# Selective-scan block between two expert layers: decay exponentials in SBUF, three PSUM tiles for the input term, and a shifted side schedule

## The diff under test

The exponential now reads one PSUM tile pA and writes one of four SBUF tiles aS. The product with B is taken in place in one of three PSUM tiles pU, and the bS tiles are gone; the scan reads aS and pU. `replicate_dt` is issued three slots ahead, at the end of a slot (before: one ahead, at its start), and waits for the exponential before it instead of for a scan; `dA` runs two slots ahead (before: one) and waits for the scan that last read its aS tile. `replicate_dtu` stays two slots ahead and waits for the scan three before its own (before: for the product two before). In the side work, the first expert layer, its final sum, the norm and the projections' first steps move one slot earlier; the z branch, the weight transpose and TOP too, while the SiLU moves one slot later.

```diff
--- before.py
+++ after.py
@@ -134,7 +134,7 @@
         lo = [[sb(f"lo{h}{i}", [P, L], F32R) for i in range(2)] for h in range(HV)]
 
         stk = [[sb(f"stk{i}{h}", [P, 2, L], F32R) for h in range(HV)] for i in range(2)]
-        bS = [sb(f"bS{i}", [P, L]) for i in range(4)]
+        aS = [sb(f"aS{i}", [P, L]) for i in range(4)]
         hS = [sb(f"hS{i}", [P, L]) for i in range(4)]
         pS = [sb(f"pS{i}", [P, L]) for i in range(8)]
         yg = [sb(f"yg{h}", [P, L]) for h in range(HV)]
@@ -145,8 +145,8 @@
         nrm = xn["w"]
 
 
-        pA = [ps(f"pA{i}") for i in range(2)]
-        pU = [ps(f"pU{i}") for i in range(2)]
+        pA = ps("pA")
+        pU = [ps(f"pU{i}") for i in range(3)]
         pY = ps("pY")
         bank = {"w": ps("bank_w"), "x": ps("bank_x")}
         pAcc = ps("pAcc")
@@ -215,28 +215,29 @@
 
 
 
-        X_FIN, X_STACK = 11, 2
-        X_E = (1, 2, 4, 5, 6, 7, 8, 9, 10)
-        X_D = (2, 4, 5, 6, 7, 8, 9, 10, 11)
-
-        Y_LN, Y_NORM, Y_XM, Y_T = 11, 12, 13, 14
-        Y_TAP = ((15, 15, 15, 15), (16, 16, 16, 16))
-        Y_Z, Y_SILU, Y_XP = (15, 16), 16, 19
+        X_FIN, X_STACK = 10, 2
+        X_E = (0, 1, 2, 3, 4, 5, 6, 7, 8)
+        X_D = (1, 2, 3, 4, 5, 6, 7, 8, 9)
+
+        Y_LN, Y_NORM, Y_XM, Y_T = 10, 11, 12, 13
+        Y_TAP = ((14, 14, 14, 14), (15, 15, 15, 16))
+        Y_Z, Y_SILU, Y_XP = (14, 15), 17, 19
         Y_DT, Y_EX, Y_LG, Y_TM, Y_HI = (20, 21), 21, 22, 24, 25
         Y_DT2, Y_DTU, Y_SPLIT = (24, 24), (25, 26), (26, 27)
         Y_B, Y_C = 23, 24
 
         W_Y1, W_OUT, W_OT, W_R, W_MS, W_X2 = 2, 3, 4, 5, 5, 6
 
-        W_ST, W_NORM, W_T, W_SWT, W_FIN = 8, 8, 9, 19, 1
+        W_ST, W_NORM, W_T, W_SWT, W_FIN = 8, 8, 9, 18, 1
         W_E = (22, 23, 24, 25, 26, 27, 28, 29, 30)
         W_D = (23, 24, 25, 26, 27, 28, 29, 30, 31)
 
         G_LN, G_NORM, G_T, G_GATE, G_BIAS = 4, 5, 7, 8, 8
 
-        GATE, TOP, TOP_SQRT, TOP_END = 10, 15, 17, 18
+        GATE, TOP, TOP_SQRT, TOP_END = 10, 14, 17, 17
 
         Y0_SLOT, SUM_LAG = 19, 5
+        A_PE, A_ACT = 3, 2
 
         def flat(x):
             return x[:].rearrange("p a d -> p (a d)")
@@ -408,19 +409,21 @@
 
             def replicate_dt(n, k):
                 h, s, q = selected(k)
+                if k % (RG * CG) == 0:
+                    pe.wait_ge(stk_ok[h], n * 128 + 128)
                 g = n * NT + k
-                if later(g - 1):
-                    pe.wait_ge(h_ok, g - 1)
-                pe.matmul(pA[k % 2][:], rep_sel[:, s, :], stk[0][h][:, q, :], start=True, stop=True).then_inc(dtrep_ok, 1)
+                if later(g):
+                    pe.wait_ge(dA_ok, g)
+                pe.matmul(pA[:], rep_sel[:, s, :], stk[0][h][:, q, :], start=True, stop=True).then_inc(dtrep_ok, 1)
 
             def replicate_dtu(n, k):
                 h, s, q = selected(k)
                 if k % (RG * CG) == 0:
                     pe.wait_ge(stk_ok[h], n * 128 + 128)
                 g = n * NT + k
-                if later(g - 1):
-                    pe.wait_ge(b_ok, g - 1)
-                pe.matmul(pU[k % 2][:], rep_sel[:, s, :], stk[1][h][:, q, :], start=True, stop=True).then_inc(durep_ok, 1)
+                if later(g - 2):
+                    pe.wait_ge(h_ok, g - 2)
+                pe.matmul(pU[g % 3][:], rep_sel[:, s, :], stk[1][h][:, q, :], start=True, stop=True).then_inc(durep_ok, 1)
 
             def state_sum(n, G):
                 r = G % RG
@@ -543,12 +546,10 @@
                 for k in range(NT):
                     if k == 0 and n == 0:
                         replicate_dtu(n, 0)
+                        replicate_dt(n, 0)
                         replicate_dtu(n, 1)
-                        replicate_dt(n, 0)
-                    if k + 1 < NT:
-                        replicate_dt(n, k + 1)
-                    elif more(n):
-                        replicate_dt(n + 1, 0)
+                        replicate_dt(n, 1)
+                        replicate_dt(n, 2)
                     if k + 2 < NT:
                         replicate_dtu(n, k + 2)
                     elif more(n):
@@ -558,6 +559,10 @@
                     if k >= SUM_LAG and (k - SUM_LAG) % CG == 0:
                         state_sum(n, (k - SUM_LAG) // CG)
                     side_slot(k, n, p, parts)
+                    if k + A_PE < NT:
+                        replicate_dt(n, k + A_PE)
+                    elif more(n):
+                        replicate_dt(n + 1, k + A_PE - NT)
 
             def constants():
                 pe.wait_ge(loads_sp, 16 * N_SP)
@@ -577,8 +582,11 @@
                 act.activation(dst, tmp, ACT.Exp, scale=-0.5).then_inc(ok, 1)
 
             def dA(n, k):
-                act.wait_ge(dtrep_ok, n * NT + k + 1)
-                act.activation(pA[k % 2][:], pA[k % 2][:], ACT.Exp, scale=a_neg[:, k:k + 1]).then_inc(dA_ok, 1)
+                g = n * NT + k
+                act.wait_ge(dtrep_ok, g + 1)
+                if later(g - 3):
+                    act.wait_ge(h_ok, g - 3)
+                act.activation(aS[k % 4][:], pA[:], ACT.Exp, scale=a_neg[:, k:k + 1]).then_inc(dA_ok, 1)
 
             def layer_rstd(c, m):
                 act.wait_ge(stats_ok[c], m + 1)
@@ -733,10 +741,11 @@
                 for k in range(NT):
                     if k == 0 and n == 0:
                         dA(n, 0)
-                    if k + 1 < NT:
-                        dA(n, k + 1)
+                        dA(n, 1)
+                    if k + A_ACT < NT:
+                        dA(n, k + A_ACT)
                     elif more(n):
-                        dA(n + 1, 0)
+                        dA(n + 1, k + A_ACT - NT)
                     side_slot(k, n, p, parts)
 
             act.preload_act_table_set("natural_log_exp_and_others")
@@ -767,7 +776,7 @@
                     dve.wait_ge(B_ok, n + 1)
                 g = n * NT + k
                 dve.wait_ge(durep_ok, g + 1)
-                dve.tensor_tensor(bS[k % 4][:], pU[k % 2][:], Brep[p][:], ALU.mult).then_inc(b_ok, 1)
+                dve.tensor_tensor(pU[g % 3][:], pU[g % 3][:], Brep[p][:], ALU.mult).then_inc(b_ok, 1)
 
             def scan(n, k):
                 g = n * NT + k
@@ -775,7 +784,7 @@
                 dve.wait_ge(b_ok, g + 1)
                 if later(g - 3):
                     dve.wait_ge(p_ok, g - 3)
-                dve.tensor_tensor_scan(hS[k % 4][:], pA[k % 2][:], bS[k % 4][:], 0.0, ALU.mult, ALU.add).then_inc(h_ok, 1)
+                dve.tensor_tensor_scan(hS[k % 4][:], aS[k % 4][:], pU[g % 3][:], 0.0, ALU.mult, ALU.add).then_inc(h_ok, 1)
 
             def layer_stats(c, src, m):
                 for a in range(TT):
```

## The program it belongs to

```python
x = x + 0.5 * ffn(layernorm(x))      # 8 experts, top 2, relu^2, plus a shared expert
x = x + ssm(layernorm(x))
x = x + 0.5 * ffn(layernorm(x))

def ssm(x):                           # d_inner 256, 16 states per channel
    xb, z = split(rmsnorm(x) @ in_proj.T)
    u  = silu(causal_conv4(xb) + conv_b)
    dt_low, B, C = split(u @ x_proj.T)
    dt = softplus(dt_low @ dt_proj.T + dt_b);  A = -exp(A_log)
    # over tokens t, for each channel and state:
    #   h = exp(dt_t * A) * h + (dt_t * u_t) * B_t ;   y_t = sum over states of h * C_t
    y  = (y + u * D) * silu(z)
    return rmsnorm(y @ out_proj.T + residual)
```

## The kernel as it stood

| | before |
|---|---|
| median of 3 executions | 1019.83 us (1018.96 to 1023.27) |
| profiled execution, own time | 1022.07 us |
| its span | 1020.1 us |
| PE (TensorE matmul) busy | 761.7 us, 75% |
| DVE (VectorE) busy | 747.1 us, 73% |
| ACT (ScalarE) busy | 472.0 us, 46% |
| POOL (GpSimd) busy | 425.9 us, 42% |
| mean granted TensorE clock | 0.866 of full speed |

### One profiled run, no edit

The page is one execution under the profiler, slowest core; times in us unless marked ns, Lnnn a source line. Parts: engine busy times, 40 slices in busy tenths (PEclk is TensorE's granted clock), DMA queues, the critical chain, the costliest instruction groups (busy, mean ns, idle before and its releaser), DMA issues. The chain is left out here.

```text
span 1020.1 us, 8185 instructions
## 1 busy us (share of the span) xinstructions
PE 761.7 (75%) x2296; PEld 316.3 (31%) x2296; DVE 747.1 (73%) x1343; ACT 472.0 (46%) x860; POOL 425.9 (42%) x348
## 2 busy tenths in 40 slices
PE   1665487769778867987798977887789679766837
PEld 0231233224333333333333432343333233232312
DVE  1430488769868887888878995898678887898632
ACT  1225353535365544645465637553565346433312
POOL 0000542574336533564257433753365335755300
PEclk9986597759799988999789978997899879957958
DMA  4201400140023200440035003320233002302002
GB/s 130 93 1 52 123 1 0 52 124 1 1 104 115 52 1 12 136 122 1 0 115 155 1 1 115 104 51 1 73 97 91 1 0 84 93 1 83 12 17 76
DMA packets 32957, 58.37 MB, mean 57 GB/s; under 512 B 6064, under 2 KB 15504, under 8 KB 32912
## 3 DMA queue, kind: packets, MB, share of 16 engines
q1 hardware_dynamic: 31760, 56.15, 19.0%
q10 hardware_dynamic: 1152, 1.70, 0.5%
HBM read 38.70 MB, written 2.36 MB: 40 GB/s over the span
## 5 line engine op out<-in xcount | busy, mean ns | idle before, releaser
L1021 POOL TENSOR_TENSOR pS<-hS,Crep 128x512 f32<-128x512 f32 x256 | 326.7, 1279 | 411.8 <-DVE hS L778 411.2
L778 DVE TENSOR_TENSOR_SCAN hS<-pA,bS 128x512 f32<-128x512 f32 x256 | 310.6, 1214 | 60.5 <-ACT pA L581 60.4
L414 PE MATMUL pA<-stk,rep_sel 128*128 128x512 f32 x256 | 160.9, 629 | 115.2 <-DVE hS L778 115.0
L581 ACT ACTIVATE pA<-pA,a_neg 128x512 f32<-128x512 f32 x256 | 166.5, 651 | 67.1 <-PE pA L414 66.5
L770 DVE TENSOR_TENSOR bS<-pU,Brep 128x512 f32<-128x512 f32 x256 | 173.5, 678 | 31.3 <-PE pU L423 30.8
L618 ACT ACTIVATE hid<-tS 128x512 f32<-128x512 f32 x144 | 90.6, 629 | 158.5 <-DVE tS L890 157.9
L395 PE MATMUL pAcc<-hid,w2T 128*128 128x512 f32 x288 | 153.5, 615 | 11.0 <-ACT hid L618 10.8
L414 PEld LDWEIGHTS pA<-stk,rep_sel 128*128 128x128 f32 x256 | 54.0, 211 | 239.2 <-DVE hS L778 197.6
L423 PE MATMUL pU<-stk,rep_sel 128*128 128x512 f32 x256 | 113.5, 444 | 12.4 <-DMA stk<-lo 12.4
L431 PE MATMUL pY<-pS,sum_sel 128*32 128x512 f32 x512 | 79.5, 697 | 14.0 <-POOL pS L1021 14.0
L389 PE MATMUL bank_w<-xnT_w,w1T 128*128 128x512 f32 x144 | 82.0, 653 | 9.0 <-DVE tS L890 8.3
(11 more groups left out here) (141 smaller groups left out, 825.9 us busy)
## 6 DMA issues: line engine op xcount, KB each, us to landing
wbc<-w_dram SPq DMA_DIRECT2D x64, 512.0 KB, 4.9
stk<-lo SPq DMA_DIRECT2D x64, 128.0 KB, 2.3
stk<-hi_dt SPq DMA_DIRECT2D x32, 128.0 KB, 2.3
stk<-hi_du SPq DMA_DIRECT2D x32, 128.0 KB, 2.3
x_in<-in_x SPq DMA_DIRECT2D x8, 256.0 KB, 6.9
out<-x SPq DMA_DIRECT2D x8, 256.0 KB, 2.6
hS<-in_rep_sel ACTq DMA_DIRECT2D x2, 256.0 KB, 7.3
w1T<-in_w1T ACTq DMA_DIRECT2D x2, 256.0 KB, 8.8
```

Of the source, the lines that this page charges most:

```text
L414: pe.matmul(pA[k % 2][:], rep_sel[:, s, :], stk[0][h][:, q, :], start=True, stop=True).then_inc(dtrep_ok, 1)
L581: act.activation(pA[k % 2][:], pA[k % 2][:], ACT.Exp, scale=a_neg[:, k:k + 1]).then_inc(dA_ok, 1)
L778: dve.tensor_tensor_scan(hS[k % 4][:], pA[k % 2][:], bS[k % 4][:], 0.0, ALU.mult, ALU.add).then_inc(h_ok, 1)
L1021: pool.tensor_tensor(pS[k % 8][:], hS[k % 4][:], Crep[p][:], ALU.mult).then_inc(p_ok, 1)
```

## Measured

Run time went down by 3.4%.

The changed kernel took 986.36 us, median of 4 executions (980.7 to 987.49), against 1019.55 us before; ratio 0.9656, 95% interval 0.9612 to 0.9700. It is 3.4% faster. The profiled execution took 987.09 us, with a span of 985.1 us and a mean granted clock of 0.874 (0.866 before).

The account below looks back on a forecast made before the run. VectorE was taken to set the pace, its idle time being what could be won. 45 us of exponential waits won less 15 returning at TensorE gave 30 off 1020: 990 us, 8 times in 10 between 968 and 1011.

Parts of the forecast that it names:

- VectorE sets the pace and the gain is its idle time: Steady stretch: VectorE busy 95.5 of 113 us an iteration, TensorE 93.5; the time to win is VectorE's idle 17.5 us.
- With two exponentials ahead, 40 to 50 of the 60.4 us in which the scan waits for one are won: VectorE's scan waiting for ScalarE's exponential: each such wait loses one further slot's time, 2 to 3.5 us; 40 to 50 go.
- 15 us come back as waits for TensorE: VectorE's coupling to TensorE, nearly as busy: part of the freed time returns as waits there, taken as 15 us.
- The x1 update's wait of 15.1 us stays: VectorE's waits for TensorE's banks, 15.1 us among them, were to stay as they were.
- The slot moves are worth zero: Side work: experts one slot sooner fill free slot 3 and pack the iteration boundary; counted as zero.
- The product in PSUM in place could cost 0.25 us a slot: VectorE's products or TensorE's replications: 64 us lost over 256 slots against 30 gained, about 1054 us; slower given 0.08.

## Looking back

### Why the prediction was right in its time and wrong in its reasons

I had predicted 990 us (968 to 1011), faster with a chance of 0.86; measured were 986.36 us. The time is hit by luck: two errors cancelled. The main cause of the gain is the slot numbers of the side work, which I had counted as zero: with them alone the kernel took 971.08 us, 4.9% less than before. The new tiles and leads, to which I had given the whole gain, make the kernel slower: with them alone it took 1027.63 us, 0.7% more, and on top of the slot numbers they cost 1.5% (986 against 971 us). What I left out altogether is TensorE's granted clock, which falls to 0.50 of full speed (1.2 GHz instead of 2.4) in places that differ from kernel to kernel.

Step by step:

- *VectorE sets the pace and the gain is its idle time.* Held in the main. Its busy time is 741.9 against 747.1 us, and in three steady iterations its listed waits fell from 49.7 to 41.7 us while their length fell from 327.6 to 317.4. (I had called a stretch of 113 us one iteration; it is 109.2 us, with 17.6 us idle, so the 17.5 us stands.)
- *With two exponentials ahead, 40 to 50 of the 60.4 us in which the scan waits for one are won.* This step failed, in its consequence. The waits went, all 60.4 of them, but removing a wait for ScalarE is not a gain while VectorE needs something else from the same queue. In front of both stood the SiLU with its table loads, 4.5 us. With the new tiles alone VectorE passed the scan and stood 3.65 us for the square root of the routing weights, where it had stood 3.74 us for the exponential. In the changed kernel the SiLU is behind that square root, but TensorE, with one PSUM tile for dt, still waits behind the SiLU (below). The cross-check: with the exponentials one ahead instead of two, all else as changed, the scan waits 39.1 us again and the kernel takes 983.96 us, no more than with two. The Trainium skill (PSUM — Partial Sum Buffer, Engine vs sequencer instructions) says that ScalarE's queue is strictly first in, first out, and the trace agrees: the square root took 0.5 us and started at 621.96, right behind the exponential that came after the second table load.
- *15 us come back as waits for TensorE.* The kind was right, the size too small. From 90 us to 940 us before and 905 us after, VectorE's waits for the second expert layer's up projection grew from 14.1 to 40.2 us, those of the same instructions without a named releaser from 1.7 to 11.7, and those for the dtu replication from 30.8 to 44.6. That is 50 us, against the 15 in the sum, and most of the 60 that went.
- *The x1 update's wait of 15.1 us stays.* Wrong: it fell to 0.3 us. Before, the last down projection and the transpose of its result stood in the same slot 11, so the chain from TensorE over ScalarE's copy and back ran while VectorE stood 2.2 us in each iteration. The experts use the free slot 3 and end in slot 9, the transpose is in slot 10: the chain has a slot to run in. The wait stood at 6.6 us in three iterations in every kernel with the old expert slots and is gone or nearly gone in every one with the new.
- *The slot moves are worth zero.* Wrong, and the largest error. Two parts count. The SiLU one slot later, that one number alone, took the kernel to 999.08 us (2.2% less): VectorE had stood twice, 3.74 us for the exponential behind the SiLU and 2.38 us for TensorE, which then had the SiLU's output to project, and of the two one wait of 3.36 us is left. TensorE had stood 5.07 us behind the SiLU, and after it projected at a granted clock of 0.50, in 3.07 us; with the SiLU later it projected at 1.00, in 1.91 us, while the scan waited. How much of the gain is the order and how much the clock was not separated. The experts, norm, taps and routing one slot sooner, with the SiLU still directly behind its taps, took it to 991.25 us (2.9% less). Both remove the same wait of the product, so in three iterations they saved 9.8 and 9.5 us by themselves and 15.2 together. And not every move pays: with the SiLU later, the routing sooner without the taps sooner costs 1.5%, 1013.79 us against 999.08. There VectorE waits for the square root (7.3 us in three iterations) and, more, for an up projection (16.9 against 6.0 us), which ran at a granted clock of 0.50 instead of 1.00.
- *The product in PSUM in place could cost 0.25 us a slot.* It did not come: the product took 688 ns (678 before), the scan 1209 ns (1214), the exponential 679 ns (651). The first two come to 5 ns a slot on VectorE, 256 times that is 1.3 us. TensorE stood 5.5 us in front of the dtu replication for a scan in the 96 slots of three iterations, 0.06 us a slot.

What makes the new tiles cost 1.5% beside the new slot numbers is read from the traces, not isolated. It is not the second lead: with the exponentials one ahead the kernel with the new tiles took 983.96 us, still 1.3% more than the slot numbers alone. In three iterations the changed kernel took 317.4 us and the slot numbers alone 312.4. By the starts of the scans the new tiles lose 6.0 us in slots 16 to 21, 5.0 us in slots 28 to 31 and 1.2 us in slots 7 to 15, and win 6.9 us in slots 22 to 27.

In slots 16 to 21 there is one PSUM tile for dt, so TensorE waits there for ScalarE's exponential, 2.60 us behind the SiLU, with all that follows in its queue. Its granted clock was 0.50 after that, the SiLU's output took 3.62 us to project (1.88 us at 1.00 with the slot numbers alone), and the product stood 2.25 us for TensorE. TensorE's idle time in front of the dt replication is the same as before the change, 114.1 against 115.2 us; what it waits for and what stands behind it are not. In slots 28 to 31 it is the up projection: moving GpSimd's and ScalarE's dt work out of the way took its waits from 41.4 to 22.5 us and these slots, in three iterations, from 36.9 to 31.3 us, while the kernel's 981.81 us is not clearly less than 986.36. The 6.9 us won in slots 22 to 27 need not be a merit of the tiles: with the slot numbers alone the clock was 0.50 in slot 22. A kernel with two dt tiles in PSUM beside the SBUF exponentials was not tried, so it stays open how much the single tile costs, how much the later place of the replication, and how much the clock.

### What to carry to other kernels

A wait "for the exponential" in a profile is a wait for ScalarE's queue: before giving that one result more buffers, look for what stands in front of it, and for the next thing that the waiting engine needs from behind the same blocker. A deeper buffer only moves the wait if there is such a thing; moving the blocker behind both, or giving a round trip between two engines a slot of its own, costs no memory; the first was worth 2% here, the second, together with the rest of the side work one slot sooner, 3%. Read the granted clock by stretch as well: over the whole run it was 0.862 to 0.878 in all but one of the profiled executions, and yet the same projection took 1.88 us in one kernel and 3.62 us in another, by where the stretches at 0.50 fell. A total that comes out as forecast does not say which part of a change did it.

### What the runs showed of the hardware

TensorE's granted clock stood at 1.00 or 0.50 for slots at a time, and at 0.50 the same work took nearly twice as long: 1.91 against 1.02 us for the two matmuls of an up projection, 3.62 against 1.88 us for the four that project the SiLU's output. It was 0.50 after TensorE had stood 5.07 us (before), and also after stretches in which it had been busy about two thirds of the time (SiLU later, routing sooner).

A table load took 1.28 us in every row above, and the change to the SiLU's table and back added just these two: the SiLU started 0.02 us after the first load ended (616.85 and 1.28, against 618.15), and the load began 0.06 us after the ACTIVATE before it ended (616.19 and 0.60, against 616.85). The Trainium skill (ScalarE: Activation LUTs, What ACT_TABLE_LOAD costs) gives 1283 ns for the load, which the trace agrees with, and another 1380 ns of drain for each change of set, which does not show as idle time in these rows. The exponential from PSUM took 28 ns longer when written to SBUF (679 against 651 ns).
